# Cross-attention layer: gate products in the projection's bank, paired V products, three score banks, new instruction orders

## What was changed

The gate products now start the accumulation in the projection's bank (`stop=False`), and the projection adds to them; `add_gate` and its tile are gone, and the residual is added from `x_bias`. The V products of two groups lie side by side in their bank and are copied in one instruction instead of two. The outputs' two transposes share one bank, and the bank set free is a third score bank. Subtraction of step 6 moves from VectorE to GpSimd, that of step 7 from GpSimd to ScalarE (as top minus masked, with the sign undone in Exp). The orders of all engines are new; the V products of a row tile are split in two calls.

```diff
+SCORE_BANKS = 3
-SUB_ON_VECTOR = (6, 15)
+SUB_ON_VECTOR = (15,)
+SUB_ON_SCALAR = (7,)
-        av_bank, stack_bank, ot_bank, on_bank = (...)
-        pair_bank = (stack_bank, score_bank[1], turn_bank[0], turn_bank[1], stack_bank, ot_bank, stack_bank, on_bank)
-        v_bank = gate_bank = av_bank
+        av_bank, stack_bank, back_bank = (...)
+        pair_bank = (stack_bank, score_bank[1], turn_bank[0], turn_bank[1], stack_bank, back_bank, score_bank[2], stack_bank)
+        v_bank = av_bank
         proj_bank = f2_bank = [stack_bank, score_bank[1]]
...
 def scores(i):
-                if i >= 2:
-                    pe.wait_ge(max_done, (i - 1) * DUO)
+                if i == 2:
+                    wait_copied(6)
+                if i >= SCORE_BANKS:
+                    pe.wait_ge(max_done, (i - SCORE_BANKS + 1) * DUO)
...
 def apply_v(n):
                 if n == 0:
-                    pe.wait_ge(gated, 1)
-                else:
-                    pe.wait_ge(av_copied, n)
+                    pe.wait_ge(v_copied, 1)
+                elif n >= 2:
+                    pe.wait_ge(av_copied, n // 2)
...
-                        last = pe.matmul(av_bank[j * COLS:(j + 1) * COLS, 0:P], ...
+                        last = pe.matmul(av_bank[j * COLS:(j + 1) * COLS, n % 2 * P:(n % 2 + 1) * P], ...
...
 def turn_outputs(n):
-                pe.wait_ge(av_copied, 2 * n + 2)
+                pe.wait_ge(av_copied, n + 1)
                 if n > 0:
-                    pe.wait_ge(o_done, n)
+                    pe.wait_ge(oT_done, n)
...
 def gate(t, k):
                 if t == 0 and k == 0:
-                    pe.wait_ge(v_copied, 1)
                     pe.wait_ge(ctx_loaded, 16)
                     pe.wait_ge(wg_loaded, 16)
-                last = pe.matmul(halves(gate_bank)[:, t, :], ctx[:, k, t::NT], wg[:, k, :],
-                                 start=k == 0, stop=k == NK - 1)
+                    wait_copied(7)
+                if t == 1 and k == 0:
+                    pe.wait_ge(max_done, STEPS * DUO)
+                pe.matmul(proj_bank[t][:, 0:D], ctx[:, k, t::NT], wg[:, k, :], start=k == 0, stop=False)
 def project_outputs(t, k):
                 last = pe.matmul(proj_bank[t][:, 0:D], oT[:, k, t * P:(t + 1) * P], wo[:, k, :],
-                                 start=k == 0, stop=k == NK - 1)
+                                 start=False, stop=k == NK - 1)
...
+            def take_from_top(i):        # ScalarE
+                act.wait_ge(max_done, (i + 1) * DUO)
+                for j in range(DUO):
+                    last = act.activation(masked[:, ring, j, :], masked[:, ring, j, :], ACT.Identity, scale=-1.0,
+                                          bias=top[:, ring, j:j + 1])
+                last.then_inc(sub_done_s, 1)
+            def copy_groups(n):
+                act.wait_ge(av_ready, 2 * n + 2)
+                act.copy(oT_wide[:, t, 2 * u:2 * u + 2, :],
+                         av_bank[:, 0:2 * P].rearrange("p (g q) -> p g q", g=2)).then_inc(av_copied, 1)
...
-            def add_gate():
-                dve.wait_ge(gate_ready, NT)
-                dve.wait_ge(x_bias_done, 1)
-                dve.tensor_tensor(x_gated[:, :, :], halves(gate_bank), x_bias[:, :, :], ALU.add).then_inc(gated, 1)
```

More of the change, by code:

```diff
@@ L128, in build @@
         y = sb("y", [P, NT, D])
-        score_bank = [bank(f"score_bank{n}") for n in range(2)]
+        score_bank = [bank(f"score_bank{n}") for n in range(SCORE_BANKS)]
         turn_bank = [bank(f"turn_bank{n}") for n in range(2)]
-        av_bank, stack_bank, ot_bank, on_bank = (bank(n) for n in ("av_bank", "stack_bank", "ot_bank", "on_bank"))
-        xt_bank = [[ot_bank, on_bank], [av_bank, stack_bank]]
-        q_bank, k_bank = [turn_bank[0], ot_bank], [turn_bank[1], on_bank]
-        pair_bank = (stack_bank, score_bank[1], turn_bank[0], turn_bank[1], stack_bank, ot_bank, stack_bank, on_bank)
+        av_bank, stack_bank, back_bank = (bank(n) for n in ("av_bank", "stack_bank", "back_bank"))
+        xt_bank = [[back_bank, score_bank[2]], [av_bank, stack_bank]]
+        q_bank, k_bank = [turn_bank[0], back_bank], [turn_bank[1], score_bank[2]]
+        pair_bank = (stack_bank, score_bank[1], turn_bank[0], turn_bank[1], stack_bank, back_bank, score_bank[2], stack_bank)
         perm_bank = score_bank[1]
-        v_bank = gate_bank = av_bank
+        v_bank = av_bank
         proj_bank = f2_bank = [stack_bank, score_bank[1]]
@@ L141, in build @@
         f1_bank = [[turn_bank[0], turn_bank[1], turn_bank[0], turn_bank[1]],
-                   [av_bank, ot_bank, on_bank, turn_bank[0]]]
+                   [av_bank, back_bank, score_bank[2], turn_bank[0]]]
         def halves(t):
@@ L166, in build @@
         scores_ready, max_done, sub_done = sem("scores_ready"), sem("max_done"), sem("sub_done")
-        sub_done_v = sem("sub_done_v")
+        sub_done_v, sub_done_s = sem("sub_done_v"), sem("sub_done_s")
         turned, exp_done, av_ready, av_copied = sem("turned"), sem("exp_done"), sem("av_ready"), sem("av_copied")
@@ L253, in last_keys, with values @@
                 project(k_bank[1], wk, 1).then_inc(k_ready, 1)
-            def values(t):
-                if t == 0:
+            def values(t, k):
+                if t == 0 and k == 0:
                     pe.wait_ge(wv_loaded, 16)
-                for k in range(NK):
-                    last = pe.matmul(halves(v_bank)[:, t, :], xT[:, k, t * P:(t + 1) * P], wv[:, k, :],
-                                     start=k == 0, stop=k == NK - 1)
-                last.then_inc(v_ready, 1)
+                last = pe.matmul(halves(v_bank)[:, t, :], xT[:, k, t * P:(t + 1) * P], wv[:, k, :],
+                                 start=k == 0, stop=k == NK - 1)
+                if k == NK - 1:
+                    last.then_inc(v_ready, 1)
             def wait_copied(u):
@@ L276, in stack_pair @@
                     pe.wait_ge(sel_set, 1)
-                if u in (4, 6):
-                    wait_copied(u - 2 if u == 6 else 0)
+                if u == 4:
+                    wait_copied(0)
+                if u == 7:
+                    wait_copied(4)
                 for kind in range(2):
@@ L297, in turn_scores @@
             def turn_scores(i):
-                on_vector = sum(n <= i for n in SUB_ON_VECTOR)
+                on_vector, on_scalar = (sum(n <= i for n in duos) for duos in (SUB_ON_VECTOR, SUB_ON_SCALAR))
                 if i in SUB_ON_VECTOR:
                     pe.wait_ge(sub_done_v, on_vector)
+                elif i in SUB_ON_SCALAR:
+                    pe.wait_ge(sub_done_s, on_scalar)
                 else:
-                    pe.wait_ge(sub_done, i + 1 - on_vector)
+                    pe.wait_ge(sub_done, i + 1 - on_vector - on_scalar)
                 if i < 2:
@@ L322, in apply_v @@
                         duo, half = divmod(j, GROUP_STEPS)
-                        last = pe.matmul(av_bank[j * COLS:(j + 1) * COLS, 0:P], v_cols[:, k, n % GROUPS * GROUP + j, :],
+                        last = pe.matmul(av_bank[j * COLS:(j + 1) * COLS, n % 2 * P:(n % 2 + 1) * P], v_cols[:, k, n % GROUPS * GROUP + j, :],
                                          probsT[:, (n * GROUP_STEPS + half) % PT_RING, duo, k, :],
@@ L336, in turn_outputs @@
                 for g in range(2):
-                    last = pe.transpose(halves(ot_bank)[:, u, g * P:(g + 1) * P], oT_wide[:, t, 2 * u + g, :], ident[:, :])
+                    last = pe.transpose(back_bank[:, g * P:(g + 1) * P], oT_wide[:, t, 2 * u + g, :], ident[:, :])
                 last.then_inc(ot_ready, 1)
@@ L345, in turn_back @@
                     pe.wait_ge(oT_done, n)
-                else:
-                    wait_copied(7)
                 flat = o_norm[:, t, :, :].rearrange("p h d -> p (h d)")
-                pe.transpose(on_bank[:, u * P:(u + 1) * P], flat[:, u * P:(u + 1) * P], ident[:, :]).then_inc(on_ready, 1)
+                pe.transpose(halves(back_bank)[:, 1, u * P:(u + 1) * P], flat[:, u * P:(u + 1) * P], ident[:, :]).then_inc(on_ready, 1)
             def gate(t, k):
                 if t == 0 and k == 0:
-                    pe.wait_ge(v_copied, 1)
                     pe.wait_ge(ctx_loaded, 16)
                     pe.wait_ge(wg_loaded, 16)
-                last = pe.matmul(halves(gate_bank)[:, t, :], ctx[:, k, t::NT], wg[:, k, :],
-                                 start=k == 0, stop=k == NK - 1)
-                if k == NK - 1:
-                    last.then_inc(gate_ready, 1)
+                    wait_copied(7)
+                if t == 1 and k == 0:
+                    pe.wait_ge(max_done, STEPS * DUO)
+                pe.matmul(proj_bank[t][:, 0:D], ctx[:, k, t::NT], wg[:, k, :], start=k == 0, stop=False)
             def project_outputs(t, k):
@@ L364, in project_outputs @@
                     pe.wait_ge(wo_loaded, 16)
-                    wait_copied(6)
-                if t == 1 and k == 0:
-                    pe.wait_ge(max_done, STEPS * DUO)
```

(162 more changed lines are left out.)

4 lines of the change are left out of this document (1 added, 3 removed).

## The program it belongs to

```python
tgt1 = _layer_norm(tgt, g1, be1)
q, k, v = (tgt1 @ W.T + b for W, b in ...)           # 16 heads of 16
score = einsum('bshd,bthd->bhst', q, k) / 4 + (1 - mask) * -1e9
p = softmax(score, axis=-1)
tgt = tgt + einsum('bhst,bthd->bshd', p, v) @ Wo.T + bo
tgt = tgt + (memory @ Wg.T + bg)                     # the gate product
tgt1 = _layer_norm(tgt, g2, be2)
out = tgt + relu(tgt1 @ W1.T + b1) @ W2.T + b2
```

## Baseline

| | |
|---|---|
| median of 3 runs | 61.44 us (60.99 to 67.03) |
| profiled execution | 60.59 us |
| its span, slowest core | 58.8 us (cores 56.8 to 58.8) |
| granted TensorE clock | 1.000 on every core |
| TensorE (PE) busy | 52.3 us, 89% |
| TensorE weight loads (PEld) | 39.9 us, 68% |
| VectorE (DVE) busy | 32.0 us, 55% |
| ScalarE (ACT) busy | 28.4 us, 48% |
| GpSimd (POOL) busy | 21.6 us, 37% |

### Profiler output for the unedited kernel

How to read it: one execution, slowest core, us unless ns; L and a number is a source line. 1 busy time by engine, 2 the same in 40 slices (tenths; PEclk the granted TensorE clock), 3 DMA queues, 4 the chain that set the end, 5 groups by cost and what they waited for, 6 DMA issues and landing times.

```text
span 58.8 us, 1217 instructions; the slowest of 8 cores (56.8 to 58.8 us)
## 1 busy us (share of the span) xinstructions
PE 52.3 (89%) x435; PEld 39.9 (68%) x435; DVE 32.0 (55%) x121; ACT 28.4 (48%) x66; POOL 21.6 (37%) x31
## 2 busy tenths in 40 slices
PE   2957999996939999999999999989999999999920
PEld 1726789883715766664665787757999889998800
DVE  1908640699994919499997897770306612000020
ACT  0082041999070697854566675766455311763000
POOL 4302500005877491927699992350002700000000
PEclk9999999999999999999999999999999999999999
DMA  0497899899899997200000000000000000002002
GB/s 0 153 126 212 256 188 175 128 207 279 245 339 282 185 218 262 69 0 0 0 0 0 0 11 0 0 6 0 11 0 0 0 0 0 0 0 89 0 0 89
DMA packets 3317, 5.19 MB, mean 88 GB/s; under 512 B 368, under 2 KB 1904, under 8 KB 3312
## 3 DMA queue, kind: packets, MB, share of 16 engines
q1 hardware_dynamic: 2448, 3.93, 27.0%
q10 hardware_dynamic: 864, 1.19, 9.1%
HBM read 4.86 MB, written 0.26 MB: 87 GB/s over the span
## 4 chain that ended last, share of the span: by engine, by line
PE 63%; DVE 13%; DMA 7%; issue 7%; POOL 3%; ACT 2%; DVEq 0%; POOLq 0%
PE turn_bank L310 8%; PE turn_bank L401 8%; DMA col<-in_cols 7%; PE score_bank L293 7%; PE score_bank L411 6%; PE stack_bank L411 6%; PE score_bank L221 5%; DVE qk_parts L674 4%; PE av_bank L323 4%; PE av_bank L357 3%; DVE masked L771 3%; DVE masked L779 2%; PE av_bank L259 2%; POOL masked L873 2%; PE turn_bank L241 2%
## 5 line engine op out<-in xcount | busy, mean ns | idle before, releaser
L873 POOL TENSOR_TENSOR masked<-masked,top 128x512 f32<-128x512 f32 x14 | 14.3, 1044 | 5.4 <-DVE top L771 5.3
L771 DVE CUSTOM_DVE_ANT_0 masked<-score_bank,mask_bias 128x256 f32<-128x256 f32 x32 | 11.9, 420 | 2.5 <-PE score_bank L293 2.2
L545 ACT ACTIVATE probsT<-turn_bank 128x512 f32<-128x512 f32 x16 | 9.3, 597 | 5.1 <-PE turn_bank L310 4.9
L310 PE MATMUL turn_bank<-ident,masked 128*128 128x128 f32 x64 | 9.7, 280 | 0.1
L310 PEld LDWEIGHTS turn_bank<-ident,masked 128*128 128x128 f32 x64 | 7.1, 141 | 2.0 <-issue 1.5
L221 PE MATMUL score_bank<-blank 128*128 128x256 f16 x27 | 6.0, 405 | 1.1 <-DVE blank L783 1.1
L293 PE MATMUL score_bank<-qk_stack 64*128 64x256 f16 x32 | 5.2, 273 | 0.5 <-DVE qk_stack L747 0.5
L221 PEld LDWEIGHTS score_bank<-blank 128*128 128x128 f16 x27 | 3.7, 143 | 2.4 <-DVE blank L783 1.1
L401 PE MATMUL turn_bank<-tT,w 128*128 128x128 f32 x40 | 5.3, 275 | 0.0
L323 PE MATMUL av_bank<-probsT,v_cols 128*32 128x128 f32 x128 | 5.2, 279 | 0.0
L401 PEld LDWEIGHTS turn_bank<-tT,w 128*128 128x128 f32 x40 | 5.0, 193 | 0.1
(11 more groups left out here) (104 smaller groups left out, 81.0 us busy)
## 6 DMA issues: line engine op xcount, KB each, us to landing
w<-in_W1T SPq DMA_DIRECT2D x1, 1024.0 KB, 16.4
w<-in_W2T SPq DMA_DIRECT2D x1, 1024.0 KB, 20.2
row<-in_rows SPq DMA_DIRECT2D x1, 384.0 KB, 17.6
x_in<-in_x SPq DMA_DIRECT2D x1, 256.0 KB, 3.8
wk<-in_WkT ACTq DMA_DIRECT2D x1, 256.0 KB, 7.1
wq<-in_WqT SPq DMA_DIRECT2D x1, 256.0 KB, 7.0
wv<-in_WvT SPq DMA_DIRECT2D x1, 256.0 KB, 8.0
mask_in<-in_mask ACTq DMA_DIRECT2D x1, 256.0 KB, 8.2
```

Source lines behind the costliest of these rows:

```text
L310: last = pe.transpose(dst[:, j, k, :], masked[:, i % SM_RING, j, k * P:(k + 1) * P], ident[:, :])
L545: act.activation(probsT[:, i % PT_RING, :, :, :], src, ACT.Exp, scale=1.0 / ROOT).then_inc(exp_done, 1)
L771: dve.tensor_tensor_reduce(masked[:, ring, j, :], halves(score_bank[i % 2])[:, j, :], mask_bias[:, t, :], 1.0, LOWEST, ALU.add, ALU.max, t ...
L873: pool.tensor_tensor(masked[:, ring, :, :], masked[:, ring, :, :], top[:, ring, :].unsqueeze(2).to_broadcast([P, DUO, S]), ALU.subtract).t ...
```

## Measured

New time over old: 0.940, so faster.

| | before | after |
|---|---|---|
| median | 61.22 us (60.48 to 67.03, 4 runs) | 57.25 us (56.7 to 59.02, 4 runs) |
| ratio, 95% interval | | 0.940 (0.924 to 0.956) |
| profiled execution | 60.59 us | 56.7 us |
| its span, slowest core | 58.8 us | 54.9 us |
| TensorE busy | 52.3 us, 89% | 50.3 us, 92% |

The kernel is 6% faster, at least twice what was forecast. In some executions, and in all of the first and the fourth experiment, cores of a die have a lower granted clock; the ratio above leaves these out, the last two experiments are told by the executions without them, and every trace is read on a core at or within 0.004 of full clock.

What follows compares the result with a forecast made beforehand. TensorE was taken to bound the kernel, so only its idle time could be won: 1.2 + 0.3, with up to 0.3 from the join before the feed-forward, gives 1.5 to 1.8 us off about 61.2, so 59.6 us; range 58.5 to 61.2.

Steps and rivals of the forecast that it cites:

- TensorE bounds the kernel, no product is taken away: Whole kernel: TensorE busy 52.3 of 58.8 us; the gate's eight products and the projection's stay, only their bank is shared.
- So what can be won is idle time of TensorE: Between 10 and 42 us: only TensorE's idle time can be won, about 1.8 us in all.
- Fewer changes between scores and transposes: In the loop: with less VectorE work and halved evictions of V products, little gain as TensorE was full, 0.3 us.
- The gaps in the head and before the gate are filled, 1.2 us: Gaps of 0.51 us before the first scores and 0.94 before the gate products; filling priced at 1.2 us.
- The first scores start no earlier: Head, VectorE: the mask's 0.43 us leaves the low parts, but the low part pulled ahead of the pair copy costs 0.48.
- After the first normalized transposes only the order moves: From the first second-normalization transpose to the end: TensorE is full, nothing is removed, only the order moves.
- The feared stall ahead of the feed-forward: Ahead of the feed-forward: VectorE's or ScalarE's new order holds a wait up, TensorE stalls 1.5 us, time 61.5 us.

Runs made afterwards that it cites:

- the first: Kernel after with TensorE's scores steps issued singly and V products one group at a time: median 62.46 us beside 61.78 for the kernel before.
- the fourth experiment: Kernel after with the old order of the head put back as far as its banks allow: 58.57 and 58.08 us, beside 60.77 for the kernel before.
- the last two experiments: Kernel after with the head's old order (58.57 and 58.08 us), and kernel after with two score banks in use (60.73 us); kernel before 60.77.

## Afterwards

### Why the prediction was right in its direction and wrong in its size

Forecast were 59.6 us and 2 to 3% (range 58.5 to 61.2); measured were 57.25 us and a ratio of 0.940 (0.924 to 0.956). The cause of most of it: TensorE changes the shape in which its array is used (64 rows for scores, 32 columns for V products, all of it for the rest) 21 times instead of 37. With three-step groups of scores and paired V products split up again and all else kept, the stretch from the first scores to the first normalized transposes took 25.22 us instead of 21.36 with 22 changes more and only 0.17 us of idle time, that is 0.168 us a change; 16 changes fewer are 2.7 us of the 3.9 us won like for like in that stretch. By the Trainium skill, page "TensorEngine Tiling (Array Packing)", section "Key Properties", changing the tiling mode, not just the tile, drains TensorE. The traces agree as far as a cost at each change goes, 0.12 to 0.17 us; what happens inside the array they do not show.

- "TensorE bounds the kernel, no product is taken away": right. It holds 63% of the chain before and 79% after.
- "So what can be won is idle time of TensorE", about 1.8 us by the gaps between 13 and 42 us: this step failed. It took busy for useful. The 64 score transposes, 128 V products and 32 score products of attention were busy 20.1 us before and 17.0 us after, with nothing taken from them. The products' durations are modelled, and a gap caused by a change of shape is covered by the end of the product before it; with eight 64-row products put in place of eight 128-row ones, 1.96 us were lost and no idle time was shown.
- "Fewer changes between scores and transposes", priced at 0.3 us together with the instructions that VectorE and ScalarE lost: the mechanism was named and mis-sized by about nine times; by the run with the groups split it was worth 2.7 us. The rows for it stood in the chain of the kernel before: 0.32 us for a lone scores step, 0.59 against 0.44 us for the transposes behind it, 0.57 us for V products. Counting the changes in the diff and multiplying was not done.
- "The gaps in the head and before the gate are filled, 1.2 us": about right. The 0.94 us before the gate went; of the 0.51 us before the first scores 0.35 stayed. In the middle stretch 0.94, 0.11 and 0.20 us of idle time went, 1.25 us. With the old order of the head put back in the new kernel, the stretch took 22.88 us instead of 21.36, with 1.45 us of gaps, but at other places: TensorE waited for ScalarE's pair copies, not for the bank of V. So how much the gate's freedom from the copy of V is worth, and how much the order beside it, was not separated.
- "The first scores start no earlier": right, 4.36 us behind ScalarE's first high part before (14.58 - 10.22), 4.43 us after (14.72 - 10.29).
- "After the first normalized transposes only the order moves": right. That stretch lost 0.76 us, and 0.68 of it are V products and a transpose that had moved ahead.
- The feared stall ahead of the feed-forward did not come; a wait of 0.20 us for the normalized rows that was there before is gone.
- The third score bank was named only as one of the things that fill that gap. Its worth is that three scores steps can follow each other without waiting: with only two banks in use under the same orders, TensorE waited 3.23 us for maxima ahead of the third steps and the stretch took 25.40 us.

The sum that the runs give: 1.25 us of idle time and 16 x 0.168 = 2.69 us of changes, 3.94 us, equal to what the stretch won like for like. So close a match is in part luck: the 0.168 is an average, measured in the same code but on another order, and it is 0.164 where the one wait of that run is taken from start to start. In the tail, with a single 64-row product at a time, a change cost 0.12. Why the two differ stays open; one candidate is that a lone scores step takes 0.32 us and two in a row take 0.33, so that splitting a group also loses the overlap of its products, which no run tests apart from the change of shape. The split between grouped scores and paired V products was not measured either. An estimate from the chain's rows gives the V products 0.5 us (four times 2 x 0.57 - 1.01) and what the products behind them save, and the scores the larger part. Scores in pairs alone, in the old kernel, gave 0.976 (0.955 to 0.996).

### What to carry to other kernels

Where TensorE is full, look at what it is full of: compare the start-to-start time of a lone group with that of several in a row, and count how often its order goes from one tile shape to another. Grouping steps of one shape was worth 0.12 to 0.17 us here for each change saved, but needs the buffers (a third score bank and a V bank for two groups) that let the group run without a wait: groups of three on two banks gave nothing (60.73 us beside 60.77), pairs on two banks a part. A wait or a freed bank that looks like a local gain may be what allows such an order.

### What the runs showed of the hardware

- A change of the array's shape costs 0.12 us (one 64-row product between full ones) to 0.168 us (scores and V products between transposes), and appears as busy time.
- One scores step (two products of 256 columns, one on each half of the rows) takes 0.32 us alone, two steps in a row take 0.33, three take 0.54. In a group of two steps that had no wait the two products of a step start 0.006 to 0.007 us apart and the next step 0.11 us later, as long as one full pair-stack product of 256 columns takes (0.22 us for two): the two halves work at the same time. In a lone step the products start 0.12 us apart, and in the third step of a group 0.11, so there they do not. The Trainium skill, "TensorEngine Tiling (Array Packing)", "Key Properties", says that different tiles can load weights and multiply in parallel; the trace agrees for the first two steps of a group (0.33 us for four products) and not for a lone step. V products, on four groups of 32 columns, start four at a time within 0.02 us.
- A wait of TensorE need not appear as idle: in the old kernel with paired scores two pairs took 0.60 and 0.75 us instead of 0.40, with no idle time in TensorE's rows; the weight load inside the second shows 0.26 us of waiting for VectorE.
